# Layer 0 of a four-layer graph kernel: one sum per block, wide incidence pieces, the mask on VectorE

## The edit

VectorE makes the mask of a row's first 2048 columns as one instruction, two blocks ahead; GpSimd makes none. The incidence goes over pairs of chunks (three pieces of 1024 columns and one of 256). The product of the high part with both parts of the features, which filled two column ranges of the sum, is issued as two products of 256 columns into one range, so that no second sum is copied and added. The features of a finished block are made by one activation of ScalarE in place of two passes of VectorE. Loads at the passage to layer 1 are issued in another order; at the passage to layer 2 the last group's keys are made during the first score steps, the first query reads the staged features, and the first adjacency tiles are loaded before the last group's store.

```diff
@@ layer 0, TensorE @@
-                    pe.matmul(bank, turned_hi[j][:, i * P:(i + 1) * P],
-                              vals[:, jb, :, :].rearrange("p s d -> p (s d)"),
-                              start=(jb == 0), stop=False, skip_group_check=True)
+                    for part in range(2):
+                        pe.matmul(bank[:, 0:D], turned_hi[j][:, i * P:(i + 1) * P], vals[:, jb, part, :],
+                                  start=(jb == 0 and part == 0), stop=False, skip_group_check=True)
                     mm = pe.matmul(bank[:, 0:D], turned_lo[j][:, i * P:(i + 1) * P], vals[:, jb, 0, :],
                                    start=False, stop=(jb == NB - 1), skip_group_check=True)
@@ layer 0, ScalarE @@
-            def side_copy(s, half, k):
+            def normalised_0(s, half, k):
 
                 b = 2 * half + k
-                act.wait_ge(s["multiplied"], NCH * (b + 1))
-
-                wait_past(act, s["sums_read"], b - 1 + s["block0"])
-                act.activation(side[k][:], sum_ps[k][:, D:2 * D], ACT.Copy).then_inc(s["side_done"], 1)
+                act.wait_ge(s["shift"], b + 1)
+
+                wait_past(act, s["stored"][k], 16 * 3 * half)
+                act.activation(new_h[k][:], new_x[k][:], ACT.Relu, bias=st(k, 19), scale=st(k, 13))\
+                   .then_inc(s["h_done"], 1)
...
-                    act.wait_ge(s["raw_done"], MASKS_POOL * b + c + 1)
+                    act.wait_ge(s["raw_done"], b + 1)
...
-                        if c == 0:
-                            side_copy(s, *previous(half, k))
+                        if c == 4:
+                            normalised_0(s, *previous(half, k))
@@ layer 0, VectorE @@
+            def mask(half, k):
+
+                b = 2 * half + k
+                wait_adj(dve, s, half, k, 0)
+
+                wait_past(dve, s["turned"], NCH * (b - 2) + MASKS)
+                dve.tensor_scalar(row[k][:, 0:MASKS * CW], row_in[k][:, 0:MASKS * CW], 0.0, None, ALU.is_gt)\
+                   .then_inc(s["raw_done"], 1)
...
             def incidence(half, k, c):
 
-                w = width(c)
+                if c % 2:
+                    return
+                w = width(c) + (width(c + 1) if c + 1 < NCH else 0)
                 dve.scalar_tensor_tensor(out=row[k][:, cols(c, w)], in0=row[k][:, cols(c, w)], scalar=st(k, 16),
                                          in1=row_in[k][:, cols(c, w)], op0=ALU.mult, op1=ALU.add,
-                                         accum_out=part[k][:, 1, c:c + 1]).then_inc(s["ready"], 1)
+                                         accum_out=part[k][:, 1, c // 2:c // 2 + 1])\
+                   .then_inc(s["ready"], min(2, NCH - c))
...
-                dve.tensor_tensor(new_x[k][:], sum_ps[k][:, 0:D], side[k][:], ALU.add).then_inc(s["sums_read"], 1)
...
-                link(dve.scalar_tensor_tensor(out=new_x[k][:], in0=new_x[k][:], scalar=st(k, 18), in1=base[k][:],
-                                              op0=ALU.mult, op1=ALU.add))
+                dve.scalar_tensor_tensor(out=new_x[k][:], in0=sum_ps[k][:, 0:D], scalar=st(k, 18), in1=base[k][:],
+                                         op0=ALU.mult, op1=ALU.add).then_inc(s["sums_read"], 1)
...
-            def epilogue_h(s, half, k, per):
-                b = 2 * half + k
-                link = chained(s["chain2"], per * b + per - 1)
-                relu_norm(link, new_x[k][:], k, lambda: dve.wait_ge(s["rstd"], b + 1), s["h_done"])
+            def shift_0(s, half, k):
+                dve.wait_ge(s["rstd"], 2 * half + k + 1)
+                dve.tensor_scalar(st(k, 19), st(k, 10), st(k, 13), -1.0, ALU.mult, ALU.mult).then_inc(s["shift"], 1)
...
+                    if b == 0 and c == 0:
+                        mask(0, 1)
+                    if c == 4 and b + 2 < NB:
+                        mask(half + 1, k)
...
+            mask(0, 0)
             degree_count(0, 0)
@@ layer 0, GpSimd @@
-                for c in range(MASKS_POOL):
...
-                    nc.gpsimd.tensor_scalar(row[k][:, cols(c, width(c))], row_in[k][:, cols(c, width(c))], 0.0, None,
-                                            ALU.is_gt).then_inc(s["raw_done"], 1)
@@ passage to layer 1, SyncE @@
-                        sp.wait_ge(s["turned"], steps * (NB - 1))
                         stored_until(PIECES[2])
                         load_ht_piece(0)
                         load_ht_piece(1)
+                        stored_until(PIECES[3])
+                        load_ht_piece(2)
...
+                sp.wait_ge(s["ready"], steps * NB)
+                load_adj_1(0)
+                load_adj_1(1)
+                sp.wait_ge(s["multiplied"], steps * NB)
+                load_h_piece(0)
+                load_h_piece(1)
+                load_adj_1(2)
+                load_h_piece(2)
                 store(NB // 2 - 1, 1)
...
-            for t in range(ADJ_RING_1):
-                load_adj_1(t)
+            load_adj_1(3)
@@ passage to layer 2 @@
+            for t in range(ADJ_RING):
+                load_adj_t(2, t)
             store_1(GROUPS - 1)
...
             def query(n, g):
                 s = layers[n]
-                pe.wait_ge(*s.at("ht_in", 16 * (g + 1)))
+                features = ht_g
+                if n == 2 and g == 0:
+                    features = staged(0)
+                else:
+                    pe.wait_ge(*s.at("ht_in", 16 * (g if n == 2 else g + 1)))
...
+                    if n == 2 and q == PREP_END_AT:
+                        prep(n, last)
```

More of the change, by code:

```diff
@@ L43 @@
 ADJ_FIRST = 4
-MASKS_POOL = 4
+MASKS = 4
 COUNTS_AT = [(4,), (5, 2), (6, 3), (), (), (), ()]
@@ L106 @@
     "key_in": {3: 32, 4: 32}, "key_hi": {3: GROUPS, 4: GROUPS}, "key_lo": {3: GROUPS, 4: GROUPS},
-    "value_in": each(16), "value_hi": each(GROUPS), "value_lo": each(GROUPS), "ht_in": each(16 * GROUPS),
+    "value_in": each(16), "value_hi": each(GROUPS), "value_lo": each(GROUPS), "ht_in": {2: 16 * (GROUPS - 1), 3: 16 * GROUPS, 4: 16 * GROUPS},
     "base_in": each(16 * GROUPS), "extra_in": {4: 16 * GROUPS}, "adj_in": each(16 * PAIRS // ADJ_RING),
@@ L316, in graph_layers @@
         att_lo = one_sb("att_lo", [P, 2, 2, MAXW], F32R)
-        one_sb("above_rows", [P, 2 * D])
+        stage_end = one_sb("stage_end", [P, 2, DC, P])
         logit = one_sb("logit", [P, 2, 2, MAXW])
@@ L320, in graph_layers @@
         type_t = one_sb("type_t", [P, DC, MAXW])
+        x_1 = one_sb("x_1", [P, 3, D])
+        h_1 = one_sb("h_1", [P, 3, D])
+        hto_1 = one_sb("hto_1", [P, 3, DC, P])
         att_t = one_sb("att_t", [P, DC, MAXW])
@@ L323, in graph_layers @@
         mixed = one_sb("mixed", [P, 3, D])
-        x_1 = one_sb("x_1", [P, 3, D])
-        h_1 = one_sb("h_1", [P, 3, D])
-        hto_1 = one_sb("hto_1", [P, 3, DC, P])
         gate = one_sb("gate", [P, 4, 2, 3])
@@ L385, in graph_layers @@
             "prep_hi", "prep_lo",
-            "side_done", "sums_read")}
+            "sums_read")}
         shared.update({name: sems(name) for name in ("adj_in", "adj_rest", "base_in")})
@@ L391, in graph_layers @@
         normed = ["var", "rstd"]
-        features = ["h_done", "h_turned", "h_out"]
+        features = ["shift", "h_done", "h_turned", "h_out"]
         own_pairs = [["stored"]]
@@ L431, in prep_bank @@
         def prep_bank(unit):
-            return ps[:, 5 + unit % 3, :]
+            return ps[:, 5 + unit % 3 if unit < UNITS - 1 else 5, :]
         def slot_of(p):
@@ L464, in staged @@
                 return stage_2[:, g]
-            part = left_row[:, (g - GROUPS + 2) * 2 * MAXW:(g - GROUPS + 3) * 2 * MAXW]
+            if g == GROUPS - 1:
+                return stage_end[:]
+            part = left_row[:, 0:2 * MAXW]
             return part.rearrange("p (b c n) -> p b c n", c=DC, n=P)
@@ L494, in load_values @@
               .then_inc(layers[n]["value_in"][c], 16)
+        PREP_END_AT = 4
         UNIT0 = [DC * g for g in range(GROUPS)]
@@ L546, in load_h_piece, with load_adj_1 @@
                   .then_inc(first["h_piece"][i], 16)
+            def load_adj_1(t):
+                source = adj_t[t] if t < (GROUPS - 1) * STEPS else adj_t_end[t - (GROUPS - 1) * STEPS]
+                sp.dma_start(adj_1[:, t % ADJ_RING_1, :, 0:GW[t // STEPS]], source)\
+                  .then_inc(first["adj_in"][t % ADJ_RING_1], 16)
             def layer_loads(n, base_from, stores, freed_by, per, freed_after):
@@ L690, in attend @@
                 s = layers[n]
[L691 to L695, removed]
+                if n > 2:
+                    for t in range(ADJ_RING):
+                        load_adj_t(n, t)
                 for p in range(-LEAD, PAIRS):
@@ L715, in attend @@
                         wait_past(sp, *s.at("stored", 16 * STORES[n] * g))
+                        if n == 2 and g == 0:
+                            sp.wait_ge(*s.at("prep_mm", UNITS))
                         load_base(n, g)
@@ L737, in attend @@
                     load_values(sp, n + 1, 2)
```

(71 more changed lines are left out.)

## The computation

```python
def _L0_gnn_ref(cur, incidence_m):
    mask = incidence_m > 0
    head = mask.astype(incidence_m.dtype)
    head = head / maximum(sqrt(sum(head * head, axis=-1, keepdims=True)), EPS)
    inc = incidence_m + head
    edge_fea = inc @ cur
    edge_degree = sum(inc, axis=-1, keepdims=True)
    return edge_fea / edge_degree

h = maximum(_layernorm(x), 0.0)
x = x + _L0_gnn_ref(h, adj)
h = maximum(_layernorm(x), 0.0)
x = x + _L1_gnn_ref(h, adj, adj, ...)   # graph attention and two typed sums
h = maximum(_layernorm(x), 0.0)
x = x + _L2_gnn_ref(h, adj, adj, ...)   # softmax(q k' + adj + adj) v
h = maximum(_layernorm(x), 0.0)
x = x + _L3_gnn_ref(h, adj, W_stack)    # two layers of softmax(...) * adj
```

## Where the time went without the edit

| | |
|---|---|
| time, median of 3 runs | 2761.85 us (2760.64 to 2762.16) |
| profiled execution: its time, its span | 2760.79 us, 2758.9 us |
| TensorE busy | 2587.9 us, 94% of the span |
| VectorE busy | 1982.2 us, 72% |
| ScalarE busy | 1531.7 us, 56% |
| GpSimd busy | 2001.0 us, 73% |
| mean granted TensorE clock | 0.991 of full speed |

### Profiler output for the unedited kernel

The page is one execution under the profiler, slowest core; times in us unless marked ns, Lnnn a source line. Parts: engine busy times, 40 slices in busy tenths (PEclk is TensorE's granted clock), DMA queues, the critical chain, the costliest instruction groups (busy, mean ns, idle before and its releaser), DMA issues. The chain is left out here.

```text
span 2758.9 us, 43119 instructions
## 1 busy us (share of the span) xinstructions
PE 2587.9 (94%) x14928; PEld 2454.3 (89%) x14928; DVE 1982.2 (72%) x3721; ACT 1531.7 (56%) x2760; POOL 2001.0 (73%) x1315
## 2 busy tenths in 40 slices
PE   3889997999999987999999999999999899999997
PEld 3777777999999976999999989999999889999997
DVE  7888885777777766677777656666667666666666
ACT  4666764566666642344444465555556555555554
POOL 4555545778887843887788877777778777787887
PEclk9999998999999999999999999999999999999999
DMA  5444544333333335333333432333334533333333
GB/s 177 142 156 163 163 136 156 94 104 104 104 108 120 104 109 189 94 109 110 115 109 104 142 117 86 114 104 104 104 102 129 170 106 109 105 115 111 100 108 108
DMA packets 198618, 331.09 MB, mean 120 GB/s; under 512 B 14464, under 2 KB 138240, under 8 KB 195072
## 3 DMA queue, kind: packets, MB, share of 16 engines
q1 hardware_dynamic: 194496, 324.40, 37.4%
q10 hardware_dynamic: 3904, 3.93, 0.5%
HBM read 286.86 MB, written 41.42 MB: 119 GB/s over the span
## 5 line engine op out<-in xcount | busy, mean ns | idle before, releaser
L2253 POOL TENSOR_TENSOR wts_lo<-ring,wts_hi 128x768 fp32r<-128x768 f32 (+1 forms) x351 | 631.5, 1800 | 289.8 <-ACT wts_hi L1512 288.7
L2261 POOL TENSOR_TENSOR ring<-ring,top_m 128x768 f32<-128x768 f32 (+1 forms) x321 | 586.2, 1826 | 43.4 <-ACT top_m L1499 43.4
L1105 PE MATMUL ps<-wts_hi,values 128*128 128x384 f32 (+1 forms) x1404 | 487.5, 347 | 29.8 <-POOL wts_lo L2253 26.8
L1512 ACT ACTIVATE wts_hi<-ring 128x768 fp32r<-128x768 f32 (+1 forms) x351 | 288.0, 821 | 384.9 <-PE ps L1109 373.6
L1066 PE MATMUL ps<-q_hi,keys 128*128 128x384 f32 (+1 forms) x1404 | 478.6, 341 | 12.1 <-DVE ring L1988 5.7
L1107 PE MATMUL ps<-wts_lo,values 128*128 128x384 f32 (+1 forms) x1404 | 467.8, 333 | 0.0
L1109 PE MATMUL ps<-wts_hi,values 128*128 128x384 f32 (+1 forms) x1404 | 467.7, 333 | 0.0
L1067 PE MATMUL ps<-q_lo,keys 128*128 128x384 f32 (+1 forms) x1404 | 467.1, 333 | 0.0
L1068 PE MATMUL ps<-q_hi,keys 128*128 128x384 f32 (+1 forms) x1404 | 466.9, 333 | 0.0
L2013 DVE TENSOR_TENSOR ps<-ps,ring 128x384 f32<-128x384 f32 (+1 forms) x648 | 355.1, 548 | 57.8 <-ACT ring L1474 23.6
L2040 DVE TENSOR_TENSOR ring<-ps,adj_ring 128x768 f32<-128x768 f32 (+1 forms) x234 | 216.3, 924 | 152.7 <-ACT ps L1487 152.0
(11 more groups left out here) (190 smaller groups left out, 5755.5 us busy)
## 6 DMA issues: line engine op xcount, KB each, us to landing
adj_ring<-in_adj_t SPq DMA_DIRECT2D x312, 384.0 KB, 3.1
adj<-in_adj_t SPq DMA_DIRECT2D x104, 384.0 KB, 3.1
row_in<-in_adj SPq DMA_DIRECT2D x26, 1024.0 KB, 5.2
row_in<-in_adj SPq DMA_DIRECT2D x26, 640.0 KB, 4.0
adj_ring<-in_adj_t_end SPq DMA_DIRECT2D x39, 256.0 KB, 3.1
ht_g<-ht_mid SPq DMA_DIRECT2D x24, 384.0 KB, 4.5
ht_mid<-hto_g SPq DMA_DIRECT2D x16, 384.0 KB, 4.7
keys<-ht_mid SPq DMA_DIRECT2D x32, 192.0 KB, 3.9
```

Source lines behind the costliest of these rows:

```text
L1105: pe.matmul(bank, values[:, jb, 0, of_d], hi[:, u, 0:wide], start=(jb == 0), stop=False, skip_group_check=True)
L1512: act.activation(wts_hi[:, t % 2, :, 0:GW[t // STEPS]], slot_of(t), ACT.Copy).then_inc(s["hi_done"], 1)
L2253: nc.gpsimd.tensor_tensor(wts_lo[:, t % 2, :, 0:wide], slot_of(t), wts_hi[:, t % 2, :, 0:wide].bitcast(F32), ALU.subtract)\
L2261: nc.gpsimd.tensor_tensor(slot_of(t), slot_of(t), top_m[:, None, 0:GW[g]].broadcast_to((P, 2, GW[g])), ALU.subtract).then_inc(s["subbed"], 1)
```

## Measured

The edit saved 0.51% of the run time.

The changed kernel took 2748.43 us (median of 5 runs, 2746.51 to 2751.22), the kernel before 2762.16 us beside it (5 runs, 2760.64 to 2764.91). The ratio is 0.9949 with a 95% interval of 0.9934 to 0.9963: faster by some 14 us, half a per cent. The forecast of 2717 us and its range missed it.

A forecast was written before the change was run, and what follows sets the result against it. In layer 0 VectorE was taken to set TensorE's pace, with TensorE becoming the bound after the change. Rows, start and the passages to layers 1 and 2 summed as 2762 - 34 + 7 - 10 - 8 = 2717 us, range 2700 to 2736.

The forecast's parts named there:

- The step that failed: Layer 0 rows: VectorE falls from 12.7 to about 11.5 us, TensorE becomes the bound at 12.9 us; 34 us saved.
- 1.2 to 2.2 forecast: Layer 0, VectorE: the mask of 2048 columns adds 1.2 to 2.2 us per row, estimated from 256-column passes.
- 1.5 forecast: Layer 0, VectorE: seven incidence pieces per row become four, saving about 1.5 us.
- The forecast row of 12.9 us: Layer 0: a row takes TensorE's busy time, 12.9 us; 26 times 1.3 us saved.
- The start: 7 us lost: Start of layer 0: row 0's mask follows VectorE's preparation and ScalarE's counts come after it; 7 us lost.
- The passage to layer 1: 10 us saved: Between layers 0 and 1: adjacency is loaded earlier, TensorE's idle time of some 17 us shrinks; 10 us saved.
- The passage to layer 2: 8 us saved: Before layer 2: about 11 us idle for the last group's features is mostly covered; 8 us saved.
- the sum: Whole kernel: 2762 - 34 + 7 - 10 - 8 = 2717 us.
- The way to a slower kernel: Layer 0: third weight load per block isn't hidden, rows take 18 us, kernel 2855 us; slower given 0.05.

## Afterwards

### Why the prediction was wrong

**The outcome and its cause.** The change won about 14 us of 2762, where 45 us were forecast. What was won net comes from the passage from layer 1 to layer 2: the kernel before with that passage alone changed took 2747.7 us, ratio 0.9942, against 0.9949 for the whole change. In that passage TensorE had waited 7.2 us for a load of the last group's features into the staging tile and 3.5 us for a load of the first query's features, and had run at a granted clock of 0.71 and 0.78 around it; with the last group's keys made during the first score steps, and the query taken from the tile already staged, both waits are gone and the clock is 1.00 from 1030 to 1050 us. The rows of layer 0, the main part of the change, take what they took: 14.25 us against 14.23. What was lost in layer 0, 10.6 us by its end, and what the passage to layer 1 gave, 9.1 us, nearly cancel.

**The step that failed: VectorE's busy time of 12.7 us a row would fall to about 11.5 us and TensorE would become the bound, 34 us saved.** None of the 34 us came. The parts were sized well. VectorE's busy time fell to 11.3 us per row (79.4 us of 100, rows of 14.25 us), the mask of 2048 columns took 1.22 us (1.2 to 2.2 forecast), six incidence pieces of 0.88 us a row became three of 1.28, 1.4 us saved (1.5 forecast), and TensorE's busy time stayed 12.8 to 12.9 us. What failed is the inference from busy times to the length of a row. VectorE was 89% busy before, its 12.7 us already 1.5 us short of the row; it was not its amount of work that held TensorE, but a chain through four engines in a fixed order: ScalarE's counts, VectorE's sum over them, GpSimd's root (hidden behind VectorE's scaling and statistics of the finished block, which stood in the same line), VectorE's inverse norm and first incidence piece, TensorE's transpose, ScalarE's and VectorE's split of it, and round again.

Of what the change took off VectorE, the add of the two sums (0.42 us) lay outside that chain by the timeline, where VectorE had idle time anyway. The two feature passes (1.1 us) had stood in front of the second incidence piece, and the mask (1.22 us) was put into the very place. And the first incidence piece, which TensorE's first stall waits for, grew from 512 to 1024 columns, 0.75 us in a row of the kernel before and 1.28 us after. Time freed elsewhere on VectorE became waiting, 1.47 and 0.84 us a row for ScalarE. TensorE's three stalls of a row (0.68, 0.43 and 0.29 us) became two (0.94 to 0.99 and 0.42 us). That these sums are alike, and the rows with them, is a coincidence of sizes. How much of the first stall's growth is due to the wider piece was not run by itself.

That order and not amount set the row is shown by moving work: with the scaling and statistics of the finished block one chunk step earlier on VectorE, and nothing added or removed, rows took 13.69 us and the kernel 2736.3 us against 2748.4 us. With the mask alone back on GpSimd, 1.22 us of work less for VectorE, rows took 14.03 us and the kernel 2736.7 us, about half of the gain being an earlier start; with both, rows took 13.50 us and the kernel 2724.7 us. With the scaling moved and two of ScalarE's counts per row left out, rows took 13.14 us and the kernel 2722.2 us. The forecast row of 12.9 us was TensorE's own time, and no kernel here reached it.

The Trainium skill, on the page "PSUM — Partial Sum Buffer", section "Engine vs sequencer instructions", says that ScalarE, VectorE and GpSimd take their queues strictly first in, first out. This trace agrees: VectorE sat idle for 1.47 us a row, waiting for ScalarE's high part of chunk 4 to make the low part, while the scaling of the finished block stood behind it in the program with its operands ready (moved one step earlier, it ran at once).

**The start: 7 us lost.** Right in kind and near in size; the whole of layer 0 ended 10.6 us later. The first transpose came 4.6 us later, and by the second row 8.8 us were lost, since its mask and counts also follow VectorE's preparation. With only the first mask moved ahead of VectorE's preparation, the first transpose came at 42.2 us instead of 48.7 and layer 1 began 7.0 us earlier.

**The passage to layer 1: 10 us saved.** Right: TensorE's wait there fell from 18.1 to 8.9 us, and the time between the last transpose of layer 0 and the first product of layer 1 from 18.8 to 9.6 us. It is not layer 0's later end that shortened the wait: in the six kernels with the new order of loads it was 8.7 to 9.4 us, with layer 0 ending anywhere from 407 to 434 us, and 18.0 us in the kernel where only the passage to layer 2 was changed. Since layer 0 itself ended 10.6 us later, layer 1 still began 1.4 us later than before.

**The passage to layer 2: 8 us saved.** Too small. It is 15.6 us by the medians of the kernel with that passage alone, with an interval of 12 to 20 us. The two waits, 10.7 us, went entirely, and a new one of 1.3 us came. A stretch at a lower clock went with them, which the sum had put at nothing: the products behind the two waits took 3.8 and 4.5 us at a clock that was 1.2 GHz in part, and take 1.9 and 2.8 us at 1.00.

**The way to a slower kernel**, a third weight load per block of products that shows and makes rows of 18 us, did not come about: it was hidden. Three products of 256 columns took 0.36 us where one of 512 and one of 256 had taken 0.345 us, by the starts in the timelines; that is 0.4 us per row at most.

With the 34 us of the rows taken out of the sum and the other terms as forecast, it would have come to 2751 us, close to the 2748.4 measured. That is in part luck: layer 0 lost more than the sum had, and the passage to layer 2 gave more.

### What to carry to other kernels

Where several in-order engines hand chunks round in a ring, the length of a step can be set by the waits between them (here two stalls a row, each with a chain of its own) and not by the busiest engine: follow one row of the timeline from one stall of the waiting engine back to the one before, and count as saved only what lies on that way. Work put on an engine with idle time is free only in the part of the step where it idles; the same 1.3 us, moved by one chunk step, was worth 0.56 us a row here, 12 to 14 us in all. A wait of TensorE at a passage between two layers was worth its length here, and at the passage to layer 2 the products that ran at the lower clock behind it some 3.5 us besides.

### What the runs showed of the hardware

VectorE's mask of 2048 columns from SBUF to SBUF took 1.22 us, 0.6 ns a column, while its incidence of 1024 columns with two inputs took 1.28 us, 1.25 ns a column. The Trainium skill describes this on the page "VectorE: DVE Perf Modes", section "Mode 2×_2P — use both read ports for one tensor": an instruction with one input in SBUF and its output there can take two elements in a cycle, with two inputs it can't. The trace agrees.

Incidence pieces of 512 columns took from 0.73 to 1.08 us in the kernel before, the long ones beside GpSimd's mask. With pieces of 1024 columns, in the changed kernel with the mask back on GpSimd, they took 1.28 us throughout, as long as without GpSimd's mask; GpSimd's one-column operations before the mask pieces grew more than before, in one row to 1.03 and 0.73 us (0.51 us at most from 200 to 400 us in the kernel before), where they take 0.19 us at the least. Whether it is the length of the piece that decides which engine's instruction grows was not tried.
